# Attention sums copied in halves, output projection spread to one matmul per step, router transposes one tile ahead, router bias moved to VectorE

## What was changed

Four edits. The copy of a pair's sums becomes two copies of 512 columns, each with its own signal, and each value matmul of the next pair's first step waits only for its half. The output projection yields after each matmul instead of after two, and takes part in steps 8 to 23 of a pair instead of steps 10 to 17. The transposes of x3 tile i+1 are issued ahead of the logits of tile i. The router bias is loaded to all 128 partitions and added by VectorE where it copied the logits, in place of one float32 matmul per tile.

```diff
             def values(x):
                 pair, kc = x // KC, x % KC
                 e.wait_ge(s["exp_done"], x + 1)
-                if kc == 0 and pair > 0:
-                    e.wait_ge(s["o_evac"], pair)
                 for hh in range(2):
+                    if kc == 0 and pair > 0:
+                        e.wait_ge(s["o_evac"], 2 * pair - 1 + hh)
...
-                        if kc == 7:
-                            mm.then_inc(s["wo_mm"], 1)
-                        yield
+                            if kc == 7 and half == 1:
+                                mm.then_inc(s["wo_mm"], 1)
+                            yield
...
-                    if st < 128 and 10 <= st % 32 < 18:
+                    if st < 128 and 8 <= st % 32 < 24:
                         next(out_of)
...
-            for i, t in enumerate(X3_ORDER):
+            def transpose_x3(i):
...
+            def route_logits(i):
                 if i == 0:
                     e.wait_ge(s["dma_rw"], 16)
-                    e.wait_ge(s["dma_rb"], 16)
                 e.wait_ge(s["x3T_ready"], i + 1)
...
-                e.matmul(pG[0][:, t * NE:(t + 1) * NE], ones[0:1, 0:128], rb_sb[0:1, 0:NE], start=False, stop=True,
-                         skip_group_check=True).then_inc(s["rlog_mm"], 1)
...
+            transpose_x3(0)
+            for i in range(NT):
+                if i + 1 < NT:
+                    transpose_x3(i + 1)
+                route_logits(i)
...
-                e.tensor_copy(out=osm[:], in_=pO[:, 0:1024]).then_inc(s["o_evac"], 1)
-                e.wait_ge(s["o_evac"], pair + 1)
+                for hh in range(2):
+                    e.tensor_copy(out=osm[:, hh * 512:(hh + 1) * 512], in_=pO[:, hh * 512:(hh + 1) * 512]
+                                  ).then_inc(s["o_evac"], 1)
+                e.wait_ge(s["o_evac"], 2 * pair + 2)
...
-            ch.tick(e.tensor_copy(out=Lg[:], in_=pG[0][:, 0:128]))
+            e.wait_ge(s["dma_rb"], 16)
+            ch.tick(e.tensor_tensor(out=te(Lg[:]), in0=te(pG[0][:, 0:128]),
+                                    in1=rb_sb[:].unsqueeze(1).broadcast_to([128, NT, NE]), op=OP.add))
```

More of the change, by code:

```diff
@@ L225, in build_nc @@
             rwT_sb = d("rwT_sb", [128, 8 * NE], BF16)
-            rb_sb = d("rb_sb", [1, NE], F32)
+            rb_sb = d("rb_sb", [128, NE], F32)
             tri = d("tri", [128, 128], BF16)
@@ L307, in sp_program @@
                     e.wait_ge(s["c_evac"], 46)
-                    e.dma_start(out=rb_sb[:], in_=io["rbv"][:, :]).then_inc(s["dma_rb"], 16)
+                    e.dma_start(out=rb_sb[:], in_=io["rbv"][0:1, :].broadcast_to([128, NE])).then_inc(s["dma_rb"], 16)
                     e.dma_start(out=gub_sb[:], in_=io["gub"][:, :]).then_inc(s["dma_rt"], 16)
@@ L893, in pe_program @@
                     e.wait_ge(s["x3T_ready"], i - 1)
+                o = X3_ORDER[i] * D
                 for c8 in range(8):
                     mm = e.transpose(pD[i % 2][:, c8 * 128:(c8 + 1) * 128],
-                                     resid[:, t * D + c8 * 128:t * D + (c8 + 1) * 128], idf[:])
+                                     resid[:, o + c8 * 128:o + (c8 + 1) * 128], idf[:])
                 mm.then_inc(s["x3_tr"], 1)
+            def route_logits(i):
                 if i == 0:
                     e.wait_ge(s["dma_rw"], 16)
-                    e.wait_ge(s["dma_rb"], 16)
                 e.wait_ge(s["x3T_ready"], i + 1)
+                t = X3_ORDER[i]
                 for c8 in range(8):
-                    e.matmul(pG[0][:, t * NE:(t + 1) * NE], x3T[i % 2][:, c8 * 128:(c8 + 1) * 128],
-                             rwT_sb[:, c8 * NE:(c8 + 1) * NE], start=(c8 == 0), stop=False,
-                             skip_group_check=True)
-                e.matmul(pG[0][:, t * NE:(t + 1) * NE], ones[0:1, 0:128], rb_sb[0:1, 0:NE], start=False, stop=True,
-                         skip_group_check=True).then_inc(s["rlog_mm"], 1)
+                    mm = e.matmul(pG[0][:, t * NE:(t + 1) * NE], x3T[i % 2][:, c8 * 128:(c8 + 1) * 128],
+                                  rwT_sb[:, c8 * NE:(c8 + 1) * NE], start=(c8 == 0), stop=(c8 == 7),
+                                  skip_group_check=True)
+                mm.then_inc(s["rlog_mm"], 1)
+            transpose_x3(0)
[3 more added lines that the diff above has]
+                route_logits(i)
             e.wait_ge(s["sel_ready"], 1)
```

## What the kernel has to compute

```python
# layer 0 attention: 16 heads of 64, one shared k and v head
q = layernorm(x) @ Wq;  k, v = split(layernorm(x) @ Wkv)
attn = softmax(q @ k.T * 0.125);  out = attn @ v           # per head
x = layernorm(x + layernorm(out @ Wo))
...                                                          # layer 0 FFN, layer 1 attention -> x3
# layer 1 FFN: router, top 4 of 8 experts
logits = x3 @ router_weight.T + router_bias
topk_logits, topk_idx = top_k(logits, 4);  w = softmax(topk_logits)
y = sum over chosen experts of w * (act(x3 @ gate_up) @ down)
```

## Baseline

| | before |
|---|---|
| time, median of 3 runs | 4068.93 us (4060.78 to 4381.45) |
| profiled execution: its time, span of the slowest core | 4088.28 us, 4086.7 us |
| spans of the 8 cores | 4010.4 to 4086.7 us |
| busy share of the span | TensorE 87%, VectorE 42%, ScalarE 47%, GpSimd 22% |
| exponentials (L1063) | 1024, mean 1184 ns |
| TensorE waiting for the copy of `pO` (L650 for L1396) | 51.9 us in 31 waits |
| starts of three successive copies of `pO` | 1064.68, 1101.13, 1139.72 us |
| router stage, first transpose to first use of the logits | 2089.4 to 2156.8 us |
| granted TensorE clock in 850 to 1290 us / 2087 to 2157 us | 0.98 / 0.51 of full |

### Its profile

The page is one execution under the profiler, slowest core; times in us unless marked ns, Lnnn a source line. Parts: engine busy times, 40 slices in busy tenths (PEclk is TensorE's granted clock), DMA queues, the critical chain, the costliest instruction groups (busy, mean ns, idle before and its releaser), DMA issues.

```text
span 4086.7 us, 63734 instructions; the slowest of 8 cores (4010.4 to 4086.7 us)
## 1 busy us (share of the span) xinstructions
PE 3544.2 (87%) x22022; PEld 1917.8 (47%) x22022; DVE 1696.3 (42%) x3340; ACT 1926.3 (47%) x2540; POOL 879.3 (22%) x932
## 2 busy tenths in 40 slices
PE   4789888988987487899873999999999999999996
PEld 2422222222222233344342677677776767776772
DVE  4322352452552505054735444344434433443445
ACT  3599989989898021231120333333333333333332
POOL 2300100100100100220011333343343334333430
PEclk9899999999999699999965999999999999999996
DMA  5299797695992367767561151525152332642214
GB/s 150 67 118 113 83 113 84 78 111 60 104 112 34 62 117 139 134 114 126 112 193 40 32 155 32 160 42 155 32 154 49 94 94 47 189 123 37 43 27 175
DMA packets 121430, 398.87 MB, mean 98 GB/s; under 512 B 66204, under 2 KB 66460, under 8 KB 97316
## 3 DMA queue, kind: packets, MB, share of 16 engines
q0 software_dynamic: 108528, 349.79, 49.9%
q1 hardware_dynamic: 12596, 45.02, 3.1%
HBM read 917.89 MB, written 163.32 MB: 265 GB/s over the span
## 4 chain that ended last, share of the span: by engine, by line
PE 66%; DMA 10%; DVE 9%; issue 6%; ACT 4%; another core or an unknown queue 4%; POOL 1%; DVEq 0%; ACTq 0%; POOLq 0%; SPq 0%
PE pD L987 12%; PE pG L962 11%; PE pU L967 11%; PE pO L650 9%; PE pQ L637 6%; PE pY L872 4%; PE pA L854 4%; ACT pTs L1063 3%; DMA wobuf<-woT 2%; DMA wibuf<-wiT 2%; DMA w1r<-w 2%; DMA xgb<-x3b,toku 2%; PE pq L597 1%; PE pS L664 1%
## 5 line engine op out<-in xcount | busy, mean ns | idle before, releaser
L1063 ACT ACTIVATE pTs<-pQ,cbias 128x1024 bf16<-128x1024 f32 x1024 | 1046.2, 1184 | 69.2 <-PE pQ L637 68.8
L962 PE MATMUL pG<-xgT,wE 128*128 128x256 bf16 x4992 | 661.2, 275 | 38.1 <-issue 23.9
L967 PE MATMUL pU<-xgT,wE 128*128 128x256 bf16 x4992 | 660.3, 274 | 21.5 <-issue 20.8
L650 PE MATMUL pO<-pTs,vv 128*128 128x512 bf16 x2048 | 631.8, 391 | 52.4 <-DVE osm L1396 51.9
L520 POOL DMA_INDIRECT wE<-wbf,widx x468 | 479.1, 1024 | 757.6 <-PE pU L967 606.8
L1770 DVE TENSOR_SCALAR resid<-pU,bsel 128x256 f32<-128x256 f32 x624 | 272.5, 478 | 773.7 <-remote 623.8
L1227 ACT ACTIVATE resid<-pG,bsel 128x256 f32<-128x256 f32 x624 | 261.7, 471 | 679.0 <-PE pU L967 411.8
L987 PE MATMUL pD<-wE,actT 128*128 128x512 bf16 x2496 | 545.1, 379 | 0.0
L962 PEld LDWEIGHTS pG<-xgT,wE 128*128 128x128 bf16 x4992 | 487.2, 99 | 120.0 <-issue 52.9
L967 PEld LDWEIGHTS pU<-xgT,wE 128*128 128x128 bf16 x4992 | 490.2, 98 | 91.5 <-issue 32.1
L637 PE MATMUL pQ<-qT,kT 64*128 64x512 bf16 x2048 | 407.3, 387 | 62.8 <-ACT pTs L1063 3.0
(11 more groups left out here) (372 smaller groups left out, 2671.6 us busy)
## 6 DMA issues: line engine op xcount, KB each, us to landing
wbf<-wexp POOLq DMA_DIRECT2D x96, 1024.0 KB, 122.1
wibuf<-wiT POOLq DMA_DIRECT2D x32, 1024.0 KB, 9.6
wobuf<-woT POOLq DMA_DIRECT2D x32, 1024.0 KB, 9.2
wE<-wbf POOLq DMA_DIRECT2D x12, 1024.0 KB
w1r<-w POOLq DMA_DIRECT2D x20, 512.0 KB, 9.7
resid<-xb SPq DMA_DIRECT2D x4, 2048.0 KB, 23.3
xst<-xb SPq DMA_DIRECT2D x4, 2048.0 KB, 27.5
yacc<-resid SPq DMA_DIRECT2D x16, 512.0 KB, 4.6
```

Of the source, the lines that this page charges most:

```text
L650: mm = e.matmul(pO[:, hh * 512:(hh + 1) * 512], vv[:, o:o + 128], pTs[:, (x % 3) * 1024 + hh * 512:(x % 3) * 1024 + (hh + 1) * 512], start ...
L962: e.matmul(pG[g % 2][:, jj * 256:(jj + 1) * 256], wE[:, o:o + 128], xs[:, c8 * 256:(c8 + 1) * 256], start=(c8 == 0), stop=(c8 == 7), skip_ ...
L967: mm = e.matmul(pU[g % 2][:, jj * 256:(jj + 1) * 256], wE[:, o:o + 128], xs[:, c8 * 256:(c8 + 1) * 256], start=(c8 == 0), stop=(c8 == 7), ...
L1063: e.activation(out=pTs[:, (x % 3) * 1024:(x % 3 + 1) * 1024], in_=pQ[x % 2][:, 0:1024], func=AF.Exp, bias=cbias[:, 0:1], scale=0.125).then ...
```

## Forecast, written ahead of the run

It took ScalarE's exponentials (1.01 us) to pace steady attention, TensorE the steps with two projection matmuls, and the projection spread to be on the critical path; +62 - 6 - 20 = +36 gave 4105 us, between 4070 and 4135.

## Timing with the edit

The kernel now needs 1.9% more time.

| | before | after |
|---|---|---|
| median of 4 executions each | 4081.71 us | 4162.56 us |
| ratio to before, 95% interval | | 1.0191 [1.0124, 1.0258] |
| profiled execution: its time, span of the slowest core | 4088.28, 4086.7 us | 4179.56, 4178.0 us |
| mean span of the 8 cores in it | 4034.3 us | 4090.2 us |
| mean span of cores 4 to 7 in it | 4022.2 us | 4061.4 us |

The change made the kernel slower, by 1.9%. The old kernel's median is 4081.71 us and not 4068.93, as a fourth execution (4094.49 us) has joined the three known before. The ratio leaves out executions in which a die was disturbed; the three that remain after the change took 4124.42, 4145.56 and 4179.56 us.

What follows compares the result with a forecast made beforehand.

Steps and rivals of the forecast that it cites:

- The mechanism: Attention, twelve projection pairs: layernorms start later, still take 16.2 us, so the copy comes some 7 us after the sums, not 1.
- the stage terms: Whole kernel: +62 us for the projection spread, -6 for halved copies, -20 for the x3 router stage, sum +36.
- The price of one projection pair: Attention, from copy to copy: 36.4 to 41.3 us, +4.9, and an estimated +0.3 for the lower clock; 5.2 each.
- +62 for the spread: Attention, output projection spread over steps 8 to 23: twelve times 5.2 us, +62 us.
- -6 for the halved copies: Attention, 31 pair boundaries: first matmul starts before the second half is copied, 0.2 us each, -6 us.
- The allowance of 0.3 us a pair for the lower clock: Projection pairs in attention: the longer stall puts TensorE at its lower clock more often, an estimated +0.3 us.
- The router term: x3 stage: tiles overlapped at about 2.4 us, last four behind the VectorE chain, about 12 us remaining after it; -20 us.

## Review

### Why the prediction was right in its direction and too low in its time

**The main cause.** The spread of the output projection makes the kernel slower. Attention runs in pairs of heads, 32 steps a pair, and in twelve of the pairs the projection of one token tile is fed in. The tile's last projection matmul moved from step 17 to step 23 of its pair. VectorE's two layernorms on that tile (16.2 us) start behind it and stand ahead of the pair's copy of the sums, for which TensorE waits. With the projection spread alone on the old kernel, attention took 1149.2 us against 1079.8, +69.4; with all of the change kept but the copy put ahead of the layernorms, it took 1066.8. With as many one-matmul steps but the last at step 17, in nine of the twelve pairs, it took 1071.0. So the place of the last matmul costs, and not the number of steps that carry one.

**The mechanism was foretold.** The prediction said that twelve copies would come some 7 us after their sums, where they came 1 us after. They did: the copies at 505.20 and 547.33 us on one core came 7.7 and 7.0 us after the last value matmul. TensorE's idle time before its first matmul after such a copy was 8.51 us, where it had been 2.42, and its total wait for the copy 102.3 us, where it had been 51.9.

**The step that failed: the stage terms were added to the time of the slowest core, with everything else held constant.** The stages that the change touches moved by 63.4 - 19.4 = +44 us in the mean of the cores, and the prediction had +36; +44 alone would have kept the kernel near 4113 us. The ratio says 1.9% of 4081.71, +78: the time is that of the slowest core, core 3 or core 1 here. The step that failed is the expert matmuls, which the change does not touch and the prediction put at nothing. On the slowest core of the profiled executions they took 1767 us before (core 1) and 1819 after (core 3), +52 of the +91 between the two spans. On cores 2 and 3 they took 1785 and 1819 us, against 1710 and 1743 before. Cores 4 to 7 had no such excess (expert matmuls 1705 to 1715 us, before 1704 to 1717): in the three executions after the change that the ratio rests on, their mean span was 4065.0 us, in the profiled one before 4022.2, +43, as the stages say.

Why the other cores were late stays open. In those three executions the slowest core stood 117, 69 and 65 us above the mean of cores 4 to 7; in eight of the old kernel that were recorded for another comparison it was 38 to 85, and in two more (4154.04 and 4160.48 us) 134 and 136. Without the spread, where attention was as short as before, the expert matmuls took 1777 and 1800 us on cores 2 and 3. So the old attention has such executions too, and one of three may be chance; whether the change makes them more frequent, no run shows.

The Trainium skill, "HBM Reference", section "Specifications (TRN2)", says that the two cores of a pair share their memory's bandwidth. That the expert matmuls of cores 2 and 3 were long together (1785 and 1819 us, the other six cores 1705 to 1741) fits it; no run here shows that the memory was the reason.

**The price of one projection pair was low as well.** The prediction was +62 for the spread and -6 for the halved copies, +56; measured were +69.4 for the spread alone, -5.6 with the halves and the router edits but no spread, and +63.4 with all. The +62 was twelve times 5.2 us, worked out from a pair that follows a late copy. In the mean of the cores, with the spread alone:

- The nine second to fourth projection pairs of a block grew by 5.4 us each, near the 5.2.
- The three first pairs grew by 6.2 each. The prediction put nothing for the projection having to wait for the last pair's division, now that it starts at step 8: 1.13 us with the spread alone, 1.34 in the changed kernel (core 3).
- The three pairs behind the projection pairs grew by 0.8 each, where it had nothing. Their first value matmuls, behind the last late copy, ran longer at the lower clock: 8, 9 and 6 of them on core 3, before 5, 5 and 0.

The allowance of 0.3 us a pair for the lower clock is part of this. In the stretch of the projection pairs (462 to 667 us on one core) the granted clock was 0.91 of full, before (463 to 647) 0.96. The lower clock was there before too: of the value matmuls behind each late copy 4.6 in the mean ran at it, and 6.4 after the change. After the 7.79 us idle that ends at 548.16 it was eight of them, near the most (nine):

```profile
548.16 1.18 PE L650 MATMUL pO<-pTs,vv 128*128 128x512 bf16 x2 [7.79 <-DVE osm L1405]
549.28 0.61 PE L637 MATMUL pQ<-qT,kT 64*128 64x512 bf16 x2
549.82 1.04 PE L650 MATMUL pO<-pTs,vv 128*128 128x512 bf16 x2
...
554.07 0.60 PE L650 MATMUL pO<-pTs,vv 128*128 128x512 bf16 x2
```

The Trainium skill, "TensorE: Matmul & The Clock Gate", section "Part 1: The HAM clock gate", gives the engine two clocks, 1.2 and 2.4 GHz, and says that activity releases the lower one. This trace agrees: 1.04 us for the two matmuls after the idle time, 0.60 once the engine had worked again.

**The router term was right.** Foretold was -20 us: tiles overlapped, the last four still behind the VectorE chain, and about 12 us from there to the end. The stage went from 70.2 to 50.8 us, -19.4, and from the chain's end at 2178.75 to the use of the logits at 2190.87 passed 12.1. A tile had been put at 2.4 us; with the logits at 2157.30, 2159.31, 2161.31 and 2162.78 it took 2.0 us and less, which changes nothing as the chain sets the time.

### What to carry to other kernels

Before work is spread evenly into the gaps of one engine, look who waits for its last piece. Here steps of 1.08 us instead of 1.29 were bought with a signal six steps later, ahead of 16.2 us of work on an engine whose program had the critical copy behind that work, and 69 us of attention were lost. Spread towards the early side as far as the inputs are ready (here the first pair's projection waited 1.34 us for a division), keep the last piece where it was, or issue the short critical copy before the long work, and then see which buffer that long work holds.

### What the runs showed beyond that

- With the copy moved ahead, `pS` (the projection's sums) was held 2.7 us beyond its last read (ended 541.46), until 544.12, because the signal sits on the layernorm's last instruction and not on the last one that reads `pS`; nine waits of 16.9 us in all stood behind it, and steps at the lower clock behind them.
- The same program's expert stage differed between cores from 1705 to 1819 us within one execution, on a stage in which TensorE is over 90% busy (95% on core 3 in 2300 to 3900 us). On core 3, the slowest, no copy of weights was named as a releaser, and the waits before the matmuls of the first product were put down to "issue" (43.1 us in 64 waits after, 20.9 in 32 before). A comparison by the slowest core alone can hide a change of 1%: without the spread its interval was 0.9891 to 1.0034, while cores 4 to 7 were within 4.4 us of each other in seven executions.
